# Attention and routed experts on one core: another order of key tiles, products of zeros ahead of the first transposes, and two up products in another place

## The chip, the cores and the metric

The kernel runs on one core of one Trainium2 chip. The time is the device time of one execution in microseconds. The median of three runs of the kernel before is 372.02 us (371.96 to 373.08). The engines are named as the profile names them: PE multiplies matrices (PEld is its loading of weights), DVE works on vectors, ACT evaluates functions, POOL does general work, and SP issues transfers.

## The reference

Two sequences of 512 latents of width 128 attend to 154 context rows each, with 16 heads of 64, and the sum then goes through a layer of 16 routed experts and one shared expert. Cut to what matters here:

```
xn   = layernorm(x)                                  # latents, 2 x 512 x 128
kv   = concat([layernorm(ctx) * gm + bm, layernorm(xn) * gl + bl])   # 154 + 512 keys
q, k, v = lat @ Wq, kv @ Wk, kv @ Wv                 # 16 heads of 64
sim  = where(mask, (q * SCALE) @ k.T, -inf);  out = softmax(sim) @ v
x    = x + out @ Wo
t    = layernorm(x)
s    = sigmoid(t @ gate_w.T) + gate_bias             # 2 of 4 groups, then 4 of 16 experts
y    = sum over chosen experts of weight * (silu(t @ w1.T) * (t @ w3.T)) @ w2.T
out  = x + y + (silu(t @ ws1.T) * (t @ ws3.T)) @ ws2.T
```

## The kernel before, in words

Each engine has a program written out by hand; semaphores alone order them. There is no scheduler.

**Start.** DVE normalises the rows of the first sequence; PE transposes the context (`turn_context`, L890 and L891, into `psS`) and the latents (`turn_latents`, L886, into `psX`); DVE scales them into `kvT` (L572 for the latents, L578 to L581 for the context). PE then makes the first queries (L1135) and the first keys (L1138) from them in one product each of full precision. A product of that kind takes two rows in the trace. ACT copies the keys to `KH` (L408) and the inputs to `kv_hi` (L463), DVE and POOL subtract to get the low parts (`KL` L623, `kv_lo` L339, `wq_lo` L333). PE's `max_scores` (L953) and DVE's reductions (L649) find the maxima of the first pair of heads, and `project_k` (L928 to L930) makes the next pair's keys between them.

**Units.** A unit is a sequence and a pair of heads; there are 16. The 672 key columns of a sequence are cut into six tiles of 128 by `KEY_AT`. The tile at column 0 covers what is left of the context, padding, and columns that the tile at column 32 has as well; those two get a bias per key (`kbias`) that takes away masked and doubled keys. Per unit, PE makes the transposed scores of tile n in `score_tile` (L979, into `psS[n % 2]`), ACT takes the exponential of it (`exp_tile`, L419, into `PR`, with the bias on two tiles), POOL adds the six tiles up (L348, L353), and PE weighs the values with them in the next unit (`weigh_values`, L989). Since there are two score buffers, tile n + 2 waits for the exponential of tile n. Between the tiles PE makes the next unit's `max_scores`; after the last it makes the next unit's keys (`project_k`, into `psS[0]`, which waits for the fifth exponential), the values (`project_v`, L946, into `psS[1]`, which waits for the sixth) and the queries.

**Experts.** In the last unit PE also begins the expert layer of the first sequence. `up(g)` is six products (L910 to L912) for the hidden rows of one pair of experts, `down(g)` a product with w2 (L923). The first `down(0)` writes into the bank from which DVE reads the last unit's output, so it waits for that (`on_done`, set by DVE L640, which follows L629, L631 and L633). `project_out` (L1018) then adds the last unit to the second sequence's rows, DVE adds it up (L663), PE transposes those rows (`turn(1)`, L860), DVE takes their mean and variance (L554), ACT the root (L441, with a load of its table), DVE normalises (L698), PE turns them back (L866) and makes the gate's logits (L874).

Of the kernel before, what the change touches and what calls it, by code (L numbers as in the profile page):

```python
# [14 lines left out]
P = 128  # L15
B, S, D = 2, 512, 128
# [3 lines left out]
UNITS = B * PAIRS  # L20
# [4 lines left out]
RW = 32  # L25
# [2 lines left out]
HALF = KEYS // 2  # L28
KT = 1 + MAIN // P

KEY_AT = [0] + [RW + P * t for t in range(KT - 1)]
C_LAT = RW + P
E_N, INTER = 16, 64
GROUPS, TOPK_GROUPS, TOPK = 4, 2, 4
# [5 lines left out]
NCH = CH + 1  # L40
# [7 lines left out]
def build(nc, ctx, xt, xT, cx, mask, maskT, lngb, wqkv, wo, gate_w, gate_b, w1, w3, w2, ws2, ident, sel, own, out):  # L48
    def sb(name, shape, dt=F32):
        return ctx.enter_context(nc.sbuf_tensor(name, shape, dt))  # L50

    def sem(name):
        return ctx.enter_context(nc.semaphore(name))
# [10 lines left out]
    kbias = sb("kbias", [P, 2, B])  # L64
# [27 lines left out]
    nmw = sb("nmw", [P, QT, 2, DH])  # L92
# [47 lines left out]
    right = [t[:, 512:1024] for t in psX]  # L140
# [10 lines left out]
    var_ready, sd_ready, pre_pe, pre_pool = sem("var_ready"), sem("sd_ready"), sem("pre_pe"), sem("pre_pool")  # L151
# [229 lines left out]
    def _(act):  # L381
# [33 lines left out]
        def exp_tile(u, par, b, n):  # L415

            act.wait_ge(st_done, u * STU + n + 1)
            bias = {0: dict(bias=kbias[:, 1, b:b + 1]), 1: dict(bias=kbias[:, 0, b:b + 1])}.get(n, {})
            nc.scalar.activation(PR[par][:, n, :, :].rearrange("p h s -> p (h s)"), psS[n % 2][:, :], ACT.Exp, scale=SCALE, **bias)\  # L419
                .then_inc(exp_done, 1)  # L420

# [435 lines left out]
    def _(pe):  # L857
# [26 lines left out]
        def turn_latents(b, dst):  # L884
            for t in range(QT):
                last = nc.tensor.transpose(dst[:, P * t:P * t + P], x_tok[:, QT * b + t, :], idf[:, :])  # L886
            last.then_inc(pre_pe, 1)

        def turn_context(b, dst):
            nc.tensor.transpose(dst[:, 0:RW], c_tok[0:RW, b, 1, :], idf[0:RW, 0:RW])  # L890
            nc.tensor.transpose(dst[:, RW:RW + P], c_tok[:, b, 0, :], idf[:, :]).then_inc(pre_pe, 1)  # L891

        def up(g):
            b, c = CHUNKS[g]
            rows = P if c < CH else INTER
            if g >= 2:
                if CHUNKS[g - 2][1] < CH:

                    pe.wait_ge(sil_done, g - 1)
                    pe.wait_ge(h_part, routed(g - 2) + 1)  # L900
                else:

                    pe.wait_ge(h_done, g - 1)
            if g % NCH == 0:

                pe.wait_ge(x2_low, b + 1)
                pe.wait_ge(w13_low, 2)
            for k in range(2):
                dst, cols = up_bank(g, k)[0:rows, :], slice(P * c, P * c + rows)
                nc.tensor.matmul(dst, w13_hi[:, k, cols], x2_hi[:, b, :], start=True, stop=False)  # L910
                nc.tensor.matmul(dst, w13_hi[:, k, cols], x2_lo[:, b, :], start=False, stop=False)  # L911
                last = nc.tensor.matmul(dst, w13_lo[:, k, cols], x2_hi[:, b, :], start=False, stop=True)  # L912
            last.then_inc(up_done, 1)

        def down(g):
            b, c = CHUNKS[g]
            rows = P if c < CH else INTER
            first, last = g % NCH == 0, g % NCH == NCH - 1
            pe.wait_ge(h_done, g + 1)
            if g == 0:  # L920

                pe.wait_ge(on_done, UNITS)
            nc.tensor.matmul(sum_bank(b), w2s[0:rows, c, :], h_tile(g)[0:rows, :], start=first, stop=last)\  # L923
                .then_inc(y_done, 1)
# [18 lines left out]
        def project_v(u, b):  # L943
            pe.wait_ge(ld_v, 16 * (u + 1))
            for t, at in enumerate(KEY_AT):
                last = nc.tensor.matmul(psS[1][:, P * t:P * t + P], kvT[:, b, at:at + P], wv[:, :], start=True, stop=True)  # L946
# [23 lines left out]
        def score_tile(u, par, n):  # L970
            if n >= 2:

                pe.wait_ge(exp_done, u * STU + n - 1)
            cols = slice(KEY_AT[n], KEY_AT[n] + P)
            parts = [(KH[par][:, cols], QH[par]), (KH[par][:, cols], QL[par]), (KL[par][:, cols], QH[par]), (KR[:, :], QR)]
# [38 lines left out]
        def project_out(u):  # L1014

            pe.wait_ge(ld_wo, 16 * (u + 1))
            pe.wait_ge(on_done, u + 1)
            nc.tensor.matmul(out_bank(u), wop[:, :], on[:, :], start=True, stop=True).then_inc(wo_done, 1)  # L1018
# [100 lines left out]
            last_denominators(u, par)  # L1119


        pe.wait_ge(ld_s, 16 * 2)

        pe.wait_ge(rows_normed, 1)
        turn_context(0, psS[1])

        pe.wait_ge(rows_normed, 2)
        turn_latents(0, left[0])

# [47 lines left out]

        for g in range(2, len(CHUNKS)):  # L1180
            up(g)
            if g == 6:
                turn_back(1)
            elif g == 7:
                gate(1)
            if g < NCH + 3:
                down(g - 2)

            if g == 2:

                project_out(UNITS - 1)
            elif g == 3:

                pe.wait_ge(acc_done, UNITS)
                turn(1)
            elif g == COMB_AT:
                turn_comb(1)
            elif g > WEIGH_AT:
                down(g - WEIGH_AT + NCH)
# [53 lines left out]
```

## Time and profile before

| | us |
|---|---|
| median of three runs | 372.02 |
| the profiled execution | 371.98 |
| its span, first to last instruction | 370.2 |
| PE busy | 347.7 (94%) |
| DVE busy | 257.5 (70%) |
| POOL busy | 214.0 (58%) |
| ACT busy | 177.5 (48%) |
| share of PE in the chain that ended last | 85% |
| shares of DVE and ACT in that chain | 6% and 6% |

The span is read in three stages: the start up to some 28 us, sixteen units of 18.3 us each up to some 320 us, and the expert layer to the end. PE's busy share is near one throughout, since it is counted while it waits for its own pipeline too, so that what can be gained is read from the chain of waits and from the idle time that stands behind an instruction in square brackets.

### The profile page before, as it was taken

What the parts mean: (1) busy time and instruction counts of PE and PEld (TensorE: products, weight loads), DVE (VectorE), ACT (ScalarE), POOL (GpSimd) and SP (SyncE); (2) the same over time, 40 slices, a digit from 0 to 9 for tenths busy, and PEclk for the clock granted to TensorE, in tenths of its full rate; (3) what the DMA queues carried; (4) which work ended last, traced back from release to release, by engine and by line L of the source; (5) the groups of instructions that cost most, each with busy time, mean ns of one, the idle gap of its engine ahead of it and who ended that gap; (6) DMA issues with size and microseconds to landing.
All of it is one profiled execution on the core that took longest, in us unless ns stands there. A gap on an engine that the chain in (4) does not pass through costs nothing.

```text
span 370.2 us, 5741 instructions
## 1 busy us (share of the span) xinstructions
PE 347.7 (94%) x2105; PEld 210.6 (57%) x2105; DVE 257.5 (70%) x440; ACT 177.5 (48%) x224; POOL 214.0 (58%) x126
## 2 busy tenths in 40 slices
PE   0679999999999999999999999999999999989996
PEld 0257474747474747474747474747474645456562
DVE  5897885848484848484848484848484856478664
ACT  2158472727272727272727272727272566138230
POOL 3356979876767667676767575858584842500000
PEclk9999999999999999999999999999999999999999
DMA  6610000000000000100000000000000000420062
GB/s 142 211 35 16 7 16 14 18 28 2 28 2 28 2 28 2 28 2 28 2 28 2 28 3 28 4 26 7 9 7 9 7 2 9 160 70 2 4 196 90
DMA packets 13696, 12.32 MB, mean 33 GB/s; under 512 B 2260, under 2 KB 10952, under 8 KB 13672
## 3 DMA queue, kind: packets, MB, share of 16 engines
q1 hardware_dynamic: 13384, 11.92, 10.6%
q8 instruction: 17, 0.28, 0.3%
q10 hardware_dynamic: 288, 0.07, 0.1%
q14 instruction: 7, 0.06, 0.0%
HBM read 11.39 MB, written 0.59 MB: 32 GB/s over the span
## 4 chain that ended last, share of the span: by engine, by line
PE 85%; DVE 6%; ACT 6%; issue 1%; DMA 1%; POOL 1%; DVEq 0%
PE psS L979 22%; PE psX L989 21%; PE psX L953 6%; PE psS L946 5%; ACT PR L419 5%; PE psX L999 4%; PE psX L1018 4%; PE psS L923 3%; PE psX L910 2%; PE psS L928 2%; PE psX L912 2%; PE psX L911 2%; PE psX L967 2%; PE psS L989 1%; PE psS L930 1%; PE psS L929 1%
## 5 line engine op out<-in xcount | busy, mean ns | idle before, releaser
L353 POOL TENSOR_TENSOR SUM<-SUM,PR 128x1024 f32<-128x1024 f32 x62 | 147.2, 2374 | 5.8
L649 DVE TENSOR_REDUCE nm<-psX 128x2 f32<-128x672 f32 x128 | 104.6, 853 | 15.7 <-PE psX L953 14.5
L348 POOL TENSOR_TENSOR SUM<-PR 128x1024 f32<-128x1024 f32 x16 | 38.4, 2397 | 83.4 <-ACT PR L419 71.2
L989 PE MATMUL psX<-PR,V 128*64 128x512 f32 x360 | 83.2, 596 | 0.0
L419 ACT ACTIVATE PR<-psS,kbias 128x1024 f32<-128x1024 f32 x32 | 34.0, 1113 | 93.0 <-PE psS L979 92.9
L419 ACT ACTIVATE PR<-psS 128x1024 f32<-128x1024 f32 x64 | 65.5, 1027 | 12.5 <-PE psS L979 11.5
L629 DVE STREAM_TRANSPOSE dturn<-psX 128x512 f32<-128x512 f32 x15 | 10.8, 717 | 62.7 <-PE psX L999 62.7
L989 PEld LDWEIGHTS psX<-PR,V 128*64 128x64 f32 x360 | 24.6, 137 | 45.2 <-issue 45.2
L953 PE MATMUL psX<-KH,QH 64*128 64x336 f32 x256 | 40.9, 354 | 2.6 <-DVE nm L649 1.1
L979 PE MATMUL psS<-QH,KH 64*128 64x512 f32 x192 | 40.2, 414 | 2.2 <-ACT PR L419 0.2
L953 PEld LDWEIGHTS psX<-KH,QH 64*128 64x128 f32 x256 | 24.0, 184 | 27.0 <-issue 13.2
L979 PE MATMUL psS<-QR,KR 64*128 64x512 f32 x192 | 38.1, 390 | 0.0
L979 PE MATMUL psS<-QH,KL 64*128 64x512 f32 x192 | 38.1, 390 | 0.0
L979 PE MATMUL psS<-QL,KH 64*128 64x512 f32 x192 | 38.0, 390 | 0.0
L658 DVE TENSOR_TENSOR nmw<-nm 128x8 f32<-128x8 f32 x16 | 27.3, 1706 | 0.6
L979 PEld LDWEIGHTS psS<-QH,KH 64*128 64x128 f32 x192 | 18.2, 184 | 10.6 <-ACT PR L419 8.0
L522 ACT ACTIVATE sil<-psX 128x512 f32<-128x512 f32 (+1 forms) x18 | 10.7, 597 | 27.9 <-PE psX L912 27.9
L946 PE MATMUL psS<-wv,kvT 128*128 128x128 f32 x192 | 24.1, 275 | 0.0
L946 PEld LDWEIGHTS psS<-wv,kvT 128*128 128x128 f32 x192 | 23.4, 191 | 0.7 <-issue 0.7
L979 PEld LDWEIGHTS psS<-QR,KR 64*128 64x128 f32 x192 | 18.3, 184 | 4.0
L979 PEld LDWEIGHTS psS<-QH,KL 64*128 64x128 f32 x192 | 18.2, 184 | 4.0
L910 PE MATMUL psX<-x_hi,w_hi 128*128 128x512 f32 (+1 forms) x36 | 18.5, 514 | 0.2
(183 smaller groups left out, 481.3 us busy)
## 6 DMA issues: line engine op xcount, KB each, us to landing
PR<-comb_rows SPq DMA_DIRECT2D x32, 128.0 KB, 3.0
wqk<-in_wqkv SPq DMA_DIRECT2D x16, 128.0 KB, 2.1
wv<-in_wqkv SPq DMA_DIRECT2D x16, 64.0 KB, 1.7
wop<-in_wo SPq DMA_DIRECT2D x16, 64.0 KB, 1.8
w1s<-in_w SPq DMA_DIRECT2D x1, 544.0 KB, 6.1
w3s<-in_w SPq DMA_DIRECT2D x1, 544.0 KB, 7.8
x_tok<-in_xt SPq DMA_DIRECT2D x2, 256.0 KB, 3.5
acc<-in_xT SPq DMA_DIRECT2D x1, 512.0 KB, 8.4
```

The lines of the kernel that those rows point to most:

```text
L348: nc.gpsimd.tensor_tensor(s[:, :, :], pr[:, 0], pr[:, 1], ALU.add).then_inc(sum_step if tiles > 2 else sum_done, 1)
L353: nc.gpsimd.tensor_tensor(s[:, :, :], s[:, :, :], pr[:, t], ALU.add)\
L419: nc.scalar.activation(PR[par][:, n, :, :].rearrange("p h s -> p (h s)"), psS[n % 2][:, :], ACT.Exp, scale=SCALE, **bias)\
L649: nc.vector.tensor_reduce(nm2[:, n // 2, n % 2, :], psX[n % 2][:, :].rearrange("p (h n) -> p h n", h=2)[:, :, 0:HALF], AX.X, ALU.max, nega ...
L658: nc.vector.tensor_tensor(nmw[:, :, :, 0], nm2[:, :, 0, :], nm2[:, :, 1, :], ALU.min).then_inc(joined, 1)
L910: nc.tensor.matmul(dst, w13_hi[:, k, cols], x2_hi[:, b, :], start=True, stop=False)
L946: last = nc.tensor.matmul(psS[1][:, P * t:P * t + P], kvT[:, b, at:at + P], wv[:, :], start=True, stop=True)
L953: last = nc.tensor.matmul(psX[n % 2][:, 512 * h:512 * h + HALF], QH[par][r, P * t:P * t + P], KH[par][r, HALF * a:HALF * a + HALF], start= ...
L979: last = nc.tensor.matmul(psS[n % 2][:, 512 * h:512 * h + S], k[r, :], q[r, :], start=j == 0, stop=j == len(parts) - 1)
L989: last = nc.tensor.matmul(value_bank(u)[cols, :], V[par][:, j, cols], PR[par][:, j, h, :], start=j == 0, stop=j == KT - 1)
L999: last = nc.tensor.matmul(den_bank(u)[DH * h:DH * h + DH, :], ones[:, :], SUM[par][:, h, :], start=True, stop=True)
L1018: nc.tensor.matmul(out_bank(u), wop[:, :], on[:, :], start=True, stop=True).then_inc(wo_done, 1)
```

## The change

Three edits. `KEY_AT` is put in another order, so that the tiles at columns 32 and 0, the two with a bias, come fifth and sixth and not second and first; `exp_tile` picks the bias by the column. Ahead of the first transposes, between them and behind them PE gets products of `nmw`, which POOL has just filled with zeros (L299), into a bank that nobody reads: six of 512 columns, one of 256, and one each of 512 and 384. In the expert loop, `down(0)` and `project_out` of the last unit move from behind `up(2)` to behind `up(3)`.

```
-KEY_AT = [0] + [RW + P * t for t in range(KT - 1)]
+KEY_AT = [RW + P * t for t in range(1, KT - 1)] + [RW, 0]
...
-            bias = {0: dict(bias=kbias[:, 1, b:b + 1]), 1: dict(bias=kbias[:, 0, b:b + 1])}.get(n, {})
+            bias = {0: dict(bias=kbias[:, 1, b:b + 1]), RW: dict(bias=kbias[:, 0, b:b + 1])}.get(KEY_AT[n], {})
...
+        pe.wait_ge(pre_pool, 6)
+        zeros = nmw[:, :, :, :].rearrange("p t h d -> p (t h d)")
+
+        def idle_products(widths):
+            for n in widths:
+                nc.tensor.matmul(right[1][:, 0:n], zeros[:, 0:P], zeros[:, 0:n], start=True, stop=True)
+
+        idle_products((S,) * 6)
         pe.wait_ge(ld_s, 16 * 2)
 
         pe.wait_ge(rows_normed, 1)
         turn_context(0, psS[1])
+        idle_products((2 * P,))
 
         pe.wait_ge(rows_normed, 2)
         turn_latents(0, left[0])
+        idle_products((S, 3 * P))
...
         for g in range(2, len(CHUNKS)):
             up(g)
+            if g == 3:
+                down(0)
+                project_out(UNITS - 1)
             if g == 6:
                 turn_back(1)
             elif g == 7:
                 gate(1)
-            if g < NCH + 3:
+            if 3 <= g < NCH + 3:
                 down(g - 2)
 
-            if g == 2:
-
-                project_out(UNITS - 1)
-            elif g == 3:
+            if g == 3:
 
                 pe.wait_ge(acc_done, UNITS)
                 turn(1)
```

On ACT, in the first unit (the others are alike), between the copy of the row maxima and the copies of the expert weights:

```order
 L425 ACTIVATE QR<-psX 128x512
 L468 ACTIVATE wq_hi<-wqk 128x256
+L419 ACTIVATE PR<-psS 128x1024 x4
 L419 ACTIVATE PR<-psS,kbias 128x1024 x2
-L419 ACTIVATE PR<-psS 128x1024 x4
 L484 ACTIVATE w_hi<-w1s 128x1088
```

The two exponentials with a bias have moved from the front of the six to the end.

On PE, at the start of its program up to the first keys (`nmw` holds zeros):

```order
 L856 UNCONDITIONAL_BRANCH
+L1128 MATMUL psX<-nmw 128x512 x6
 L890 MATMUL psS<-idf,c_tok 128x32
 L891 MATMUL psS<-idf,c_tok 128x128
+L1128 MATMUL psX<-nmw 128x256
 L886 MATMUL psX<-idf,x_tok 128x128 x4
+L1128 MATMUL psX<-nmw 128x512
+L1128 MATMUL psX<-nmw 128x384
-L1135 MATMUL psX<-kvT,wqk 128x512
-L1138 MATMUL psS<-kvT,wqk 128x336 x2
+L1146 MATMUL psX<-kvT,wqk 128x512
+L1149 MATMUL psS<-kvT,wqk 128x336 x2
```

Nine products are new; the first queries and keys stay in place (L1146 and L1149 now).

On PE, in the expert loop from the last product of `up(2)` to `turn(1)`, in the kernel before:

```order
L912 MATMUL psX<-x_hi,w_lo 128x512
L923 MATMUL psS<-hT,w2s 128x512
L1018 MATMUL psS<-on,wop 128x512
L910 MATMUL psX<-x_hi,w_hi 128x512
L911 MATMUL psX<-x_lo,w_hi 128x512
L912 MATMUL psX<-x_hi,w_lo 128x512
L910 MATMUL psX<-x_hi,w_hi 128x512
L911 MATMUL psX<-x_lo,w_hi 128x512
L912 MATMUL psX<-x_hi,w_lo 128x512
L923 MATMUL psS<-hT,w2s 128x512
L860 MATMUL psS<-idf,acc 128x128 x4
```

And the same place in the changed kernel:

```order
L912 MATMUL psX<-x_hi,w_lo 128x512
L910 MATMUL psX<-x_hi,w_hi 128x512
L911 MATMUL psX<-x_lo,w_hi 128x512
L912 MATMUL psX<-x_hi,w_lo 128x512
L910 MATMUL psX<-x_hi,w_hi 128x512
L911 MATMUL psX<-x_lo,w_hi 128x512
L912 MATMUL psX<-x_hi,w_lo 128x512
L923 MATMUL psS<-hT,w2s 128x512
L1018 MATMUL psS<-on,wop 128x512
L923 MATMUL psS<-hT,w2s 128x512
L860 MATMUL psS<-idf,acc 128x128 x4
```

The six products of `up(3)` stand ahead of `down(0)` and `project_out` now; `down(1)` and `turn(1)` follow those directly.

## Rows read from the trace of the kernel before

**Rows 1.** Page, costliest groups: the exponentials; count, busy, mean ns, idle before.

```profile
L419 ACT ACTIVATE PR<-psS,kbias 128x1024 f32<-128x1024 f32 x32 | 34.0, 1113 | 93.0 <-PE psS L979 92.9
L419 ACT ACTIVATE PR<-psS 128x1024 f32<-128x1024 f32 x64 | 65.5, 1027 | 12.5 <-PE psS L979 11.5
```

**Rows 2.** Chain of waits, 174.4 to 183.5 us: start, length, what.

```profile
175.78 1.12 ACT PR L419
...
176.94 1.18 PE psS L979 x6
```

**Rows 3.** Waits of PEld: us in total, times, longest.

```profile
PEld psS L979 <- ACT PR L419: 8.0, 16, 0.6
```

**Rows 4.** Timeline of ACT, 175 to 184.5 us: start, length, [idle before].

```profile
175.78 2.12 ACT L419 ACTIVATE PR<-psS,kbias 128x1024 f32<-128x1024 f32 x2 [6.54 <-PE psS L979]
180.63 2.14 ACT L419 ACTIVATE PR<-psS 128x1024 f32<-128x1024 f32 x2 [0.18 <-PE psS L979]
```

**Rows 5.** Timeline of PEld, 181 to 184 us.

```profile
182.93 1.24 PEld L946 LDWEIGHTS psS<-wv,kvT 128*128 128x128 f32 x10
```

**Rows 6.** Timeline of PE, 9 to 29 us.

```profile
9.91 0.28 PE L890 MATMUL psS<-idf,c_tok 32*128 32x32 f32 x1 [9.91 <-DVE c_tok L567]
...
11.06 1.12 PE L886 MATMUL psX<-idf,x_tok 128*128 128x128 f32 x4 [0.46 <-DVE x_tok L567]
13.44 2.07 PE L1135 MATMUL psX<-kvT,wqk 128*128 128x512 f32 x2 [1.27 <-DVE kvT L572]
15.31 2.49 PE L1138 MATMUL psS<-kvT,wqk 128*128 128x336 f32 x4
18.71 0.57 PE L953 MATMUL psX<-KH,QH 64*128 64x336 f32 x4 [0.91 <-ACT KH L408]
...
21.75 0.39 PE L928 MATMUL psS<-kv_hi,wq_hi 128*128 128x336 f32 x1 [0.29 <-POOL wq_lo L333]
...
26.61 0.63 PE L886 MATMUL psX<-idf,x_tok 128*128 128x128 f32 x4
```

**Rows 7.** Busy time by windows: PE, PEld, DVE, ACT, POOL, granted clock, DMA, GB/s.

```profile
13.00:16.00 3.00, 2.56 (x4) 1.09 (x5) 2.44 (x8) 0.54 (x2) 2.41 (x3) 1.00 0.80 236
```

**Rows 8.** Timeline of POOL, 0 to 29 us.

```profile
1.24 0.52 POOL L299 MEMSET nmw<- 128x512 f32 x1
...
13.59 3.34 POOL L327 TENSOR_SCALAR x_tok<-x_tok,mv,sd 128x128 f32<-128x128 f32 x4 [5.35 <-DVE sd L562]
```

**Rows 9.** Timeline of DVE, 9 to 29 us.

```profile
12.62 0.77 DVE L572 TENSOR_SCALAR kvT<-psX,gb 128x512 f32<-128x512 f32 x1
...
14.76 0.37 DVE L581 TENSOR_TENSOR kvT<-kvT,lat 128x160 f32<-128x160 f32 x1
...
17.87 0.38 DVE L557 BATCH_NORM_AGGREGATE mv<-stats 128x2 f32<-128x6 f32 x4
18.60 0.86 DVE L623 TENSOR_TENSOR KL<-psS,KH 128x672 fp32r<-128x672 f32 x1 [0.34 <-ACT KH L408]
...
23.31 3.15 DVE L649 TENSOR_REDUCE nm<-psX 128x2 f32<-128x672 f32 x4 [0.47 <-PE psX L953]
```

**Rows 10.** Timeline of PE, 320 to 332 us.

```profile
325.39 1.10 PE L923 MATMUL psS<-hT,w2s 128*128 128x512 f32 x2 [1.09 <-DVE on L640]
```

**Rows 11.** Chain of waits, 318 to 331 us.

```profile
326.49 0.86 PE psS L1018 x2
...
329.59 0.44 PE psS L860 x4
```

**Rows 12.** Timeline of DVE, 320 to 336 us.

```profile
327.38 0.69 DVE L663 TENSOR_TENSOR acc<-acc,psS 128x512 f32<-128x512 f32 x1 [0.81 <-PE psS L1018]
...
330.16 0.88 DVE L554 BATCH_NORM_STATS2 stats<-psS 128x6 f32<-128x128 f32 x4
```

**Rows 13.** Timeline of ACT, 320 to 345 us.

```profile
331.46 0.60 ACT L522 ACTIVATE sil<-psX 128x512 f32<-128x512 f32 x1 [2.10 <-PE psX L912]
332.08 1.28 ACT L441 ACT_TABLE_LOAD   x1
```

## The prediction

> **What bounds the kernel now.** I read the chain of waits first, then for each of the three edits the timeline of the engine that waits there. The chain is PE's for most of the span; what else stands in it is short and recurs. In the middle of the span it leaves PE once per unit, for the exponential of the first key tile: 1.12 us on ACT from 175.78, after which PE takes up the third tile at 176.94 [rows 2]. The waits of PEld say that this happens 16 times for 8.0 us, half a microsecond each [rows 3]. At the start PE is the slow one: its first products take 2.07 and 2.49 us [rows 6], and DVE and ACT wait for them. In the expert layer PE stands still for 1.09 us ahead of `down(0)`, which waits for DVE's last output [rows 10]. Each edit aims at one of these places, so each is summed by itself.
>
> **Key tiles with a bias last.** An exponential with a bias takes 1.113 us, one without 1.027 [rows 1]; the difference is 0.086. The first exponential of a unit is on the chain, and PE is released as soon as it ends, so a tile without a bias there releases PE 0.086 us earlier. Fifteen units have this wait on the first tile. In the sixteenth wait, in the last unit, the tile is the third, which has no bias now either; that unit gains nothing. What follows in a unit (the maxima of DVE, the later tiles) hangs on PE's third tile and moves with it.
>
> The two biases don't go away; they stand at the fifth and sixth tile, and `project_v` waits for the sixth. In the trace the last two exponentials take 2.14 us from 180.63 [rows 4] and end at 182.77; PEld takes up `project_v` at 182.93 [rows 5]. The biased pair at the unit's front, back to back, takes 2.12 [rows 4], so two of 1.113 overlap by 0.11. Two unbiased ones back to back would take 1.95, so the pair at 180.63 holds some 0.19 us in which ACT waited for PE. The fifth may become 0.086 longer inside that. The sixth then starts 0.086 earlier with PE, lasts 0.086 longer, and ends at 182.77 as before, while `project_v` is ready for it at 182.84. That leaves 0.07 for a semaphore, which takes 0.04 elsewhere (PE follows at 176.94 an exponential that ended at 176.90 [rows 2]). So the gain holds, by 0.03 us. If instead both biases add up, the sixth ends at 182.86, PE goes on at 182.90 and not at 182.84, and 0.03 of each 0.086 is left. The ends are 15 x 0.03 = 0.5 and 15 x 0.086 = 1.3; a loss is excluded, since even the serial case keeps something. I take 1.2, near the upper end, because the pair's 2.14 shows the slack, and give away 0.1 for units in which it is smaller.
>
> **Products of zeros.** PE's rows are slow up to 17.80 and not from 18.71. The granted clock reads 1.00 in 13 to 16 us [rows 7], so that column doesn't show it; the rows do. Four rows of 336 columns take 2.49 us [rows 6], less 0.2 of lead-in 0.57 each; two rows of 512 columns take 0.86 later [rows 11], which is 0.28 for 336. That is the lower of the engine's two levels (1.2 GHz) against the higher (2.4). Ahead of the rise PE had worked without a gap from 13.44 to 17.80, and little before.
>
> The six products can start when `nmw` is zeroed, at 1.76 [rows 8]. One takes two rows of 512: 1.75 us at the lower level (2 x 0.57 x 512/336), 0.86 at the higher. If the level rises as far into them as it did into the work from 13.44 on, at 17.80 to 18.71, they end between 9.2 and 9.7. The context's transposes start at 9.91 [rows 6], so they don't wait; products of 256 and of 896 columns (0.43 and 1.5 at the higher level) fit behind 9.9 + 0.6 and behind 11.06 + 0.6 and end at 13.2, ahead of the 13.44 at which the queries' product starts. Even an end at 11 instead of 9.5 would cost nothing: DVE takes the latents at 12.62, straight behind its own work [rows 9].
>
> At the higher level the queries are done at 14.5 and not 15.5. The keys' product can't start earlier, as its input is ready at 15.13 (14.76 + 0.37 [rows 9]), but it ends at 15.25 + 1.13 + 0.2 = 16.6 and not at 17.8. Of these 1.2 us DVE can use only part: ahead of `KL` at 18.60 it has statistics that end at 18.25 [rows 9], since POOL's rows for them are ready at 16.93 (13.59 + 3.34 [rows 8]). `KL` and the first maxima come 0.33 earlier (its idle time before it was 0.34). Next `project_k` stands between the maxima on PE. It waited 0.29 for POOL's `wq_lo` [rows 6]; that hangs on the keys' product through three copies and comes some 1.2 us earlier, so this wait goes too. Together 0.33 + 0.29 = 0.62. DVE's maxima from 23.31 on run without a gap into the first unit, after an idle time of 0.47 [rows 9], so the gain can reach 0.33 + 0.47 = 0.8. The lower end is the case of a level that doesn't rise in time, among the rivals. I take 0.6.
>
> The Trainium skill, in "TensorE: Matmul & The Clock Gate", Part 4 on transposes, says that the full clock doesn't engage for transposes, as they don't count as work. Four transposes take 1.12 us at 11.06 and 0.63 at 26.61 [rows 6], so here they do run at the higher level once it is there; whether they hold it no row shows. By that rule the few transposes and short products after 9.9 could let the level fall before 13.44, and the start would give nothing: a rival below.
>
> **Two up products ahead of `down(0)`.** PE's idle 1.09 us goes, and so does the lead-in of the first row behind it: `down(0)` takes 1.10 in the chain and the product behind it 0.86 [rows 10, 11], which is 0.24. `up(3)` needs the banks of `up(1)`, which DVE has freed before it turns to the last unit's output, so it starts where PE fell idle, at 324.30 (325.39 - 1.09), and ends 1.38 later, at 325.7 (before, it lay between `project_out`, which ends at 326.49 + 0.86 = 327.35, and `down(1)`, 0.86 ahead of `turn(1)` at 329.59 [rows 11]); the output that released PE at 325.39 is ready by then. `down(0)`, `project_out` and `down(1)` follow at 0.86 each up to 328.27, and `turn(1)` comes at 328.27 and not 329.59 [rows 11]: 1.32 earlier. It waits for DVE's addition, which follows `project_out`; that ends 0.07 later than before, so the addition, 327.38 + 0.69 [rows 12], ends at 328.13, still in time.
>
> What is late next is DVE. The next chunk's two steps of 0.7 follow the addition and end at 329.56, so the statistics (330.16 before [rows 12]) come only 0.6 earlier. But the root of the variance waits on ACT behind an activation which hangs on PE, at 331.46, with the table's load at 332.08 [rows 13]; that comes 1.32 earlier, and with statistics done at some 330.9 (329.56 + 0.88 + 0.4 for their sum), the load starts there, 1.16 earlier. The normalised rows are there at 334.1, while PE is busy with `up(6)` up to 334.6. So PE keeps its 1.32, and the gate, the weights' way through memory and the end follow from PE. The ends: 0.6 if DVE's order decides after all, 1.33 if nothing does, and below nothing only the 0.07 by which `project_out` ends later. I take 1.3.
>
> **Sum.** The profiled execution took 371.98 us, 1.78 more than its span, and is 0.04 below the median. 1.2 + 0.6 + 1.3 = 3.1 us less gives 368.9. None of it lies beside another part: the first is in the units, the second ahead of them, the third behind them.
>
> **Rivals.**
> *The sixth exponential becomes the wait.* The 0.03 us above is small; if it is missing in most units, 0.5 comes from the tiles and not 1.2: 369.6. Against it: the pair's slack in rows 4.
> *The start gives nothing*, because the level falls between the products and 13.44, or rises at the same moment whatever runs before: 369.5. For it: the page's rule and a gap-free stretch before the rise. Against it: PE paused for 0.91 us ahead of 18.71 [rows 6] and still ran at the higher level.
> *DVE sets the pace in the expert layer*: 0.6 there: 369.6.
> *All three shrink*, so that the change hardly does what it says: 0.5 + 0 + 0.6 gives 370.9.
> *Products of zeros don't raise the level: slower.* Then six of 1.75 end at 12.3, the context's transposes (0.7), 256 columns (0.87), the latents' transposes (1.12) and 896 columns (3.06) end at 18.1, the queries at 20.2 and the keys at 22.5 in place of 17.8. With 4.7 lost and 2.5 gained the time is 374.2. It decides as soon as more than 2.5 is lost at the start. For it: no row of before shows such a product by itself. Against it: PE at the start was slow after idling, whatever its data. The Trainium skill, same page, Part 1, "What's actually happening", has the clock follow how busy the engine has been and names no values; by that the products raise it, and no run here shows it yet.
>
> **Chances.** The forecast, 368.3 to 369.4 with its own bounds: 0.60. The sixth exponential 0.11, the start 0.12, DVE 0.05, all three 0.06, slower 0.06. A measurement of this kernel tells about 0.3%, 1.1 us, from no change. Faster by more (below 370.9) are the first four: 0.88; the case at 370.9 is no change, 0.06; slower 0.06. The range begins at 368.0: every part at its upper end gives 368.5, and runs of one kernel lie up to 1 us apart (371.96 to 373.08), of which I take half. It ends at 370.4, which takes in each rival that comes alone but the slower one.
>
> **What would show it.** Right: rows at the start of 0.43 per 512 columns at 13.44 and a keys' product that ends near 16.6; the third tile of a unit 0.086 us earlier behind its first exponential, each unit shorter by 0.08, and no wait of `project_v` for ACT; no idle time ahead of `down(0)`, and `turn(1)` 4.0 us after `up(2)` ends and not 5.3. Wrong: first rows of 1.0 us still at 13.44, a late first transpose, a new wait of PEld at L946, or a unit as long as before.

## The result, and the profile after

The changed kernel takes 368.54 us (median of four executions, 368.46 to 368.73). The kernel before, on the same chip, takes 371.99 us (371.94 to 373.08). The ratio is 0.9889, with a 95% interval of 0.987 to 0.9908; the quotient of the two medians would be 0.9907. The medians differ by 3.45 us, and the two profiled executions by 3.25 (371.98 to 368.73); their spans are 370.2 and 366.9 us. Executions of one kernel fall into groups some 1.3 us apart, also within these comparisons; the experiments below are read by these groups, with the mean granted clock of each execution beside them.

**The tiles.** First the page's groups of the exponentials (count, busy us, mean ns, idle before), against [rows 1]:

```profile
L419 ACT ACTIVATE PR<-psS 128x1024 f32<-128x1024 f32 x64 | 64.0, 1026 | 102.5 <-PE psS L979 102.4
L419 ACT ACTIVATE PR<-psS,kbias 128x1024 f32<-128x1024 f32 x32 | 35.3, 1117 | 3.3 <-PE psS L979 3.3
```

The biased tiles are as many as before and nearly as long (1117 and 1113 ns). What has changed is which group has the idle time ahead of it: 92.9 us stood before the biased ones, since a unit began with them; now 102.4 stand before the plain ones. The wait of PEld for the exponential (us in total, times, longest) answers to [rows 3]:

```profile
PEld psS L979 <- ACT PR L419: 6.8, 17, 0.6
```

It was 8.0 us in 16 waits; one more short one has come and 1.2 us are gone. One unit on ACT (start, length, idle before), against [rows 4]:

```profile
174.25 1.96 ACT L419 ACTIVATE PR<-psS 128x1024 f32<-128x1024 f32 x2 [6.54 <-PE psS L979]
...
179.04 2.19 ACT L419 ACTIVATE PR<-psS,kbias 128x1024 f32<-128x1024 f32 x2 [0.21 <-PE psS L979]
```

The pair at the unit's end, biased now, takes 2.19 and not 2.14, and ends at 181.23. PEld, against [rows 5], waits for the first exponential and comes to the values' product without a bracket, that is without a wait:

```profile
175.33 0.19 PEld L979 LDWEIGHTS psS<-QH,KH 64*128 64x128 f32 x2 [0.39 <-ACT PR L419]
...
181.33 1.46 PEld L946 LDWEIGHTS psS<-wv,kvT 128*128 128x128 f32 x12
```

**The start.** PE's timeline, 0 to 29 us (x: instructions in a row), against [rows 6]:

```profile
1.81 7.76 PE L1128 MATMUL psX<-nmw 128*128 128x512 f32 x12 [1.81 <-POOL nmw L299]
9.89 0.21 PE L890 MATMUL psS<-idf,c_tok 32*128 32x32 f32 x1 [0.32 <-DVE c_tok L567]
...
11.03 0.66 PE L886 MATMUL psX<-idf,x_tok 128*128 128x128 f32 x4 [0.24 <-DVE x_tok L567]
11.53 1.67 PE L1128 MATMUL psX<-nmw 128*128 128x512 f32 x4
13.42 1.13 PE L1146 MATMUL psX<-kvT,wqk 128*128 128x512 f32 x2 [0.22 <-DVE kvT L572]
15.17 1.40 PE L1149 MATMUL psS<-kvT,wqk 128*128 128x336 f32 x4 [0.62 <-DVE kvT L581]
...
20.90 0.42 PE L928 MATMUL psS<-kv_hi,wq_hi 128*128 128x336 f32 x1
...
23.41 0.42 PE L953 MATMUL psX<-KH,QH 64*128 64x336 f32 x2 [0.80 <-DVE nm L649]
24.17 0.42 PE L953 MATMUL psX<-KH,QH 64*128 64x336 f32 x2 [0.34 <-DVE nm L649]
24.93 0.50 PE L928 MATMUL psX<-kv_hi,wq_hi 128*128 128x512 f32 x1 [0.34 <-DVE nm L649]
...
27.36 0.42 PE L953 MATMUL psX<-KH,QH 64*128 64x336 f32 x2 [0.51 <-DVE QL L617]
```

Six products of zeros in twelve rows end at 9.57. The queries take 1.13 us where they took 2.07, the keys 1.40 where they took 2.49, and end at 16.57 and not at 17.80. `project_k` at 20.90 has no wait left. DVE, against [rows 9]:

```profile
18.15 0.82 DVE L623 TENSOR_TENSOR KL<-psS,KH 128x672 fp32r<-128x672 f32 x1
18.89 1.61 DVE L649 TENSOR_REDUCE nm<-psX 128x2 f32<-128x672 f32 x2
...
22.49 3.15 DVE L649 TENSOR_REDUCE nm<-psX 128x2 f32<-128x672 f32 x4 [0.40 <-PE psX L953]
```

`KL` starts at 18.15 and not at 18.60, the last four maxima of the start at 22.49 and not at 23.31. The units' first product (`max_scores`) starts at 27.36; in the chain of before it starts at 28.18.

**The expert layer.** The chain of waits from `down(0)` on (start, length, what), against [rows 10, 11]:

```profile
323.51 0.86 PE psS L923 x2
324.37 0.86 PE psS L1018 x2
325.23 0.86 PE psS L923 x2
326.09 0.58 PE psS L860 x4
```

Nothing stands between the products now. `turn(1)` comes at 326.09 and not at 329.59, but takes 0.58 and not 0.44. Its weight load shows why (timeline of PEld), as does the addition ahead of it on DVE, against [rows 12]:

```profile
326.00 0.42 PEld L860 LDWEIGHTS psS<-idf,acc 128*128 128x128 f32 x4 [0.75 <-DVE acc L663]
```

```profile
325.27 0.69 DVE L663 TENSOR_TENSOR acc<-acc,psS 128x512 f32<-128x512 f32 x1 [0.90 <-PE psS L1018]
```

The addition ends at 325.96, 0.13 ahead of PE's row at 326.09, but PEld needs it earlier: it starts this load at 326.00, 0.09 ahead of PE's row, where in the kernel before it started it at 329.00, 0.59 ahead of 329.59. The load of the root's table starts at 328.72 on ACT, 3.36 earlier than in [rows 13].

**The ledger by the two traces.** Three rows of the chain divide the span: the units' first product, the values' product of the fifteenth unit, and the last addition. Before:

```profile
28.18 0.42 PE psX L953 x2
...
294.08 1.34 PE psS L946 x12
...
367.11 0.69 DVE acc L817
```

And after, where the first of the three is at 27.36:

```profile
291.91 1.34 PE psS L946 x12
...
363.75 0.69 DVE acc L817
```

The first product comes 0.82 us earlier. The values' product comes 2.17 earlier, so the units give 1.35. The last unit gives 0.02 (its end, that is `up(2)`'s, 324.30 to 322.11). The last addition comes 3.36 earlier, so the expert layer gives 1.17. The sum, 3.36, is the difference of the spans (3.3).

### The profile page after: what moved, and what is told of

The parts are those of the page before. It is cut to its first block, busy times and chain, and to the rows that moved or that the text cites. A ratio compares the mean times of both kernels' runs of the same rounds, so it can differ in the third digit from the quotient of the medians.

```text
span 366.9 us, 5777 instructions
## 1 busy us (share of the span) xinstructions
PE 354.9 (97%) x2123; PEld 213.1 (58%) x2123; DVE 256.3 (70%) x440; ACT 177.4 (48%) x224; POOL 214.0 (58%) x126
## 3 DMA queue, kind: packets, MB, share of 16 engines
q1 hardware_dynamic: 13384, 11.92, 10.8%
## 4 chain that ended last, share of the span: by engine, by line
PE 84%; DVE 6%; ACT 3%; DMA 2%; SPq 2%; issue 1%; POOL 1%; DVEq 0%
PE psS L979 24%; PE psX L989 22%; PE psX L953 7%; PE psS L946 5%; PE psX L999 4%; PE psX L1018 4%; PE psS L923 2%; ACT PR L419 2%; SPq L282 2%; PE psS L928 2%; PE psX L967 2%; DVE nm L649 2%; PE psS L989 1%; PE psX L910 1%; PE psS L929 1%; PE psS L930 1%
## 5 line engine op out<-in xcount | busy, mean ns | idle before, releaser
L419 ACT ACTIVATE PR<-psS 128x1024 f32<-128x1024 f32 x64 | 64.0, 1026 | 102.5 <-PE psS L979 102.4
L419 ACT ACTIVATE PR<-psS,kbias 128x1024 f32<-128x1024 f32 x32 | 35.3, 1117 | 3.3 <-PE psS L979 3.3
L658 DVE TENSOR_TENSOR nmw<-nm 128x8 f32<-128x8 f32 x16 | 26.1, 1632 | 0.6
L979 PEld LDWEIGHTS psS<-QL,KH 64*128 64x128 f32 x192 | 18.2, 185 | 0.7
```

Source lines behind the costliest of these rows:

```text
L658: nc.vector.tensor_tensor(nmw[:, :, :, 0], nm2[:, :, 0, :], nm2[:, :, 1, :], ALU.min).then_inc(joined, 1)
L979: last = nc.tensor.matmul(psS[n % 2][:, 512 * h:512 * h + S], k[r, :], q[r, :], start=j == 0, stop=j == len(parts) - 1)
```

## The experiments

Four groups ran on four chips, each group with runs of the kernel before beside it. Edits are shown against the kernel named.

### Each edit alone, and all three

Against before; each diff shows the part of the change that the kernel keeps, cut to its main lines, and the rest is as before. Tiles alone (the bias is picked by the column, as in the change):

```
-KEY_AT = [0] + [RW + P * t for t in range(KT - 1)]
+KEY_AT = [RW + P * t for t in range(1, KT - 1)] + [RW, 0]
```

> Only the key tiles are put in the other order; no products of zeros, the expert loop as before. Theory (each part pays in its own place, and the tiles pay 0.09 us in each of fifteen units): 1.3 to 1.4 us faster than before, unit for unit 0.09 us, the start and the expert layer unchanged. Rival (the parts lean on one another, and the units were shorter because they began in another phase of POOL and DVE after the faster start): clearly under 1.2, near the 0.5 at which both biases add up at the sixth exponential.

Zeros alone:

```
+        idle_products((S,) * 6)
         pe.wait_ge(ld_s, 16 * 2)
...
+        idle_products((2 * P,))
...
+        idle_products((S, 3 * P))
```

> Only the products of zeros are added. Theory: 0.8 us faster, all of it gained before the first score tile, units and expert layer as before. Rival of the forecast (DVE's idle 0.33 and PE's 0.29 are all that can go): 0.6. Rival that parts lean on one another: the gain at the first score tile is given back in the first unit and the time is within 0.3 of before.

Up products alone:

```
+            if g == 3:
+                down(0)
+                project_out(UNITS - 1)
...
-            if g < NCH + 3:
+            if 3 <= g < NCH + 3:
...
-            if g == 2:
-                project_out(UNITS - 1)
```

> Only the two up products are moved ahead of the first down product. Theory: 1.2 us faster; PE's idle 1.09 and the lead-in of 0.24 go, and turn(1) gives back 0.14 because DVE's addition comes a little after down(1). Rival (DVE's order decides in the expert layer): 0.6 faster. If the three single gains add up to 3.3 to 3.4 and to the gain of all three, nothing is shared between them.

All three (the changed kernel once more):

> All three parts, the changed kernel again, beside the single parts on one chip. Theory: 3.3 to 3.5 us faster, the sum of the three. Rival (parts lean on one another): the sum of the three single gains differs from it by more than 0.4.

| kernel | median (range), executions | ratio to before, 95% |
|---|---|---|
| before | 372.86 (371.13 to 374.27), 29 | |
| tiles | 370.56 (370.08 to 371.92), 12 | 0.9957, 0.9939 to 0.9974 |
| zeros | 372.33 (371.03 to 373.07), 12 | 0.9994, 0.9978 to 1.001 |
| up products | 371.84 (370.32 to 373.05), 12 | 0.9972, 0.9952 to 0.9992 |
| all three | 368.62 (368.49 to 368.73), 6 | 0.9895, 0.9875 to 0.9916 |

By medians nothing adds up, since the kernels spread differently. The lower group of tiles (eight executions, 370.08 to 370.63) and of up products (five, 370.32 to 370.77) stand some 1.3 us below the lower group of before (fourteen, 371.13 to 372.04), middle to middle, as expected of both. Zeros has three executions at 371.03 to 371.30, some 0.7 below the same middle, and nine at 372.28 to 373.07; the nine have a mean granted clock of 0.991 to 0.995, the three of 0.999 or 1.0. All three together lie 3.1 below that middle, and the lower groups of the single parts add up to 3.3, so the parts don't lean on one another by more than 0.2. So the start's gain is there and something that goes with the clock takes it away again in most executions. What and where was open.

The profiled executions of the three, all with the clock at 1.0, show the parts without any grouping. From the units' first product to the fifteenth unit's values it is 265.90 us in before, 264.56 in tiles alone, 265.93 in zeros and 265.94 in up products. From `up(2)`'s first row to the last addition it is 44.46, 44.46, 44.48 and 43.27. So the tiles give 1.34 in the units and nothing behind them, the up products 1.19 behind the units and nothing in them, as in all three together (1.35 and 1.17).

### Which of the products of zeros does it

Against before, only the six ahead of the context's transposes:

```
+        idle_products((S,) * 6)
         pe.wait_ge(ld_s, 16 * 2)
```

> The kernel before with the six products of zeros ahead of the first transposes, and none of the later ones. Theory A (the level that the six have raised is still there at 13.4, since PE had pauses of 0.9 us before without losing it): the queries' product takes 1.1 us, the keys' ends near 16.6, 0.8 us faster. Theory B (transposes don't count as work, so the level has fallen again by 13.4): the queries' product takes 2.07 us as before, and the time is within 0.2 of before.

It took 371.98 us (371.40 to 373.36, 10 executions; before 371.86, 371.45 to 373.42, 31 executions; ratio 1.0001, 0.9982 to 1.002). The windows of its profiled execution (busy us of PE, PEld, DVE, ACT, POOL, then the granted clock) and PE's timeline:

```profile
10.00:12.00 2.00, 0.89 (x5) 0.46 (x5) 2.00 (x10) 0.00 (x0) 0.00 (x0) 1.00 0.98 342
12.00:14.00 2.00, 0.72 (x1) 0.50 (x2) 1.79 (x10) 0.30 (x1) 0.57 (x1) 0.77 0.77 249
14.00:16.00 2.00, 2.00 (x4) 0.75 (x3) 1.45 (x5) 0.60 (x1) 2.00 (x4) 0.50 0.57 167
```

```profile
1.81 7.62 PE L1127 MATMUL psX<-nmw 128*128 128x512 f32 x12 [1.81 <-POOL nmw L299]
...
10.90 0.66 PE L886 MATMUL psX<-idf,x_tok 128*128 128x128 f32 x4 [0.67 <-DVE x_tok L567]
13.28 2.07 PE L1143 MATMUL psX<-kvT,wqk 128*128 128x512 f32 x2 [1.73 <-DVE kvT L572]
15.15 2.00 PE L1146 MATMUL psS<-kvT,wqk 128*128 128x336 f32 x4
```

The six products raise the level: the four latents' transposes behind them take 0.66 and not 1.12, so transposes do run at the higher level here. But the granted clock falls to half, 1.2 GHz of 2.4, while PE has transposes and idle time alone (between 9.43 and 13.28), and the queries take 2.07 us again. Without the products in between, the six are worth nothing by the median. That is the rival *the start gives nothing*, true by the median of the six products alone; in the profiled execution the keys still take 2.00 and not 2.49 us. By the Trainium skill ("TensorE: Matmul & The Clock Gate", Part 4 on transposes) transposes don't count as work in the same way as products; the fall here agrees with that, but PE was idle for part of that time as well, and this run doesn't tell the two apart.

The other three alone (256 columns behind the context's transposes, 512 and 384 behind the latents'):

```
         turn_context(0, psS[1])
+        idle_products((2 * P,))
...
         turn_latents(0, left[0])
+        idle_products((S, 3 * P))
```

> The kernel before with the three later products of zeros (256 columns, then 512 and 384), and not the six ahead of the first transposes. Theory (the six raise the level, the later ones alone come too late): the 256 columns take 0.9 us and the 896 some 3 us at the lower level, the queries' product starts 1.5 to 2 us later than 13.4; the level rises a little earlier in return; 0.5 to 2 us slower than before. Rival (the later three are what matters): 0.6 to 0.8 faster, as with all nine.

It took 371.92 (371.09 to 373.25, 10; ratio 1.0006, 0.9986 to 1.0025). The expected loss isn't there, so this expectation was wrong. PE's timeline:

```profile
11.92 2.90 PE L1127 MATMUL psX<-nmw 128*128 128x512 f32 x4
14.65 1.02 PE L1144 MATMUL psX<-kvT,wqk 128*128 128x512 f32 x2
15.51 1.29 PE L1147 MATMUL psS<-kvT,wqk 128*128 128x336 f32 x4
```

The products run at the lower level and push the queries to 14.65, but by then the level has risen, and the keys end at 16.8, 0.2 behind the changed kernel's 16.57. So the three later products alone raise the level in time here, and the six are not needed for that. Five executions lie at 371.09 to 371.32 with the clock at 0.999 or 1.0, five at 372.52 to 373.25 with 0.994 or 0.995. The profiled one, at 372.52, shows where the clock goes:

```profile
24.00:26.00 2.00, 1.49 (x5) 1.06 (x6) 1.90 (x5) 0.00 (x0) 0.00 (x0) 0.66 0.00 0
26.00:28.00 2.00, 2.00 (x10) 1.69 (x8) 1.46 (x3) 0.60 (x1) 0.00 (x0) 0.50 0.00 0
28.00:30.00 2.00, 1.57 (x12) 1.17 (x12) 1.51 (x2) 0.90 (x2) 0.74 (x1) 0.99 0.00 0
```

The granted clock falls to half at some 25 us and is back at 28.

### Which of the moved tiles does it

Against before (the bias is picked by column in both). The biased tile at column 0 stays first, the other goes last:

```
-KEY_AT = [0] + [RW + P * t for t in range(KT - 1)]
+KEY_AT = [0] + [RW + P * t for t in range(1, KT - 1)] + [RW]
```

> Only the key tiles: the tile at column 0 first, the four without a bias, and the tile at column 32 last. Theory (only the first exponential of a unit is on the chain): the same time as before, within 0.2, although the second exponential is shorter. Rival (both exponentials at the front count, through ACT's order or POOL's earlier start): half the tiles' gain, 0.6 to 0.7 faster.

The first tile has no bias; the biased ones are the second and the last:

```
+KEY_AT = [RW + P, RW] + [RW + P * t for t in range(2, KT - 1)] + [0]
```

> Only the key tiles: one without a bias first, the tile at column 32 second, three without a bias, the tile at column 0 last. Theory (only the first counts): 1.3 to 1.4 us faster, as with both at the end. Rival (both count): 0.6 to 0.7 faster.

With the bias still on the first tile: 372.46 (371.37 to 374.24, 10; ratio 1.0007, 0.9987 to 1.0028), no gain. With it on the second and the last: 370.66 (370.36 to 372.22, 10; ratio 0.9977, 0.9959 to 0.9995), six executions at 370.36 to 370.70 as with tiles alone. So only the first exponential counts, and the second may have a bias or not. The profiled execution of the first of the two, at 374.24, is one without products of zeros, and it has the fall too:

```profile
24.96 0.65 PE L953 MATMUL psX<-KH,QH 64*128 64x336 f32 x2 [0.34 <-DVE nm L649]
25.73 0.80 PE L928 MATMUL psX<-kv_hi,wq_hi 128*128 128x512 f32 x1
```

These rows take 0.42 and 0.50 in the changed kernel (24.17 and 24.93 above). So a kernel with the start of before has the fall as well.

### Where the fall lies, and the order ahead of `turn(1)`

A group on a further chip (before 373.05, 371.71 to 374.24, 23 executions). The first is the changed kernel with the two products ahead of `up(4)` swapped:

```
             if g == 3:
-                down(0)
                 project_out(UNITS - 1)
+                down(0)
```

> The changed kernel with project_out of the last unit ahead of down(0), behind the same up(3). Theory (turn(1) waits 0.14 us for DVE's addition, which waits for project_out): the addition comes 0.86 us earlier, turn(1) follows down(1) without a gap, 0.14 less than the changed kernel, about 368.4. Rival (the gap in front of turn(1) is hidden by what follows): the same as the changed kernel.

It took 369.12 (368.46 to 371.07, 6; ratio 0.9911, 0.9889 to 0.9933): three executions at 368.46 to 368.62 with the clock at 1.0, three at 369.62 to 371.07 with 0.991 to 0.995. The profiled one, at 371.07, has the fall at 25 to 33 us; what follows lies far behind that. The chain around `turn(1)`:

```profile
326.87 1.72 PE psS L923 x4
328.59 0.44 PE psS L860 x4
```

`turn(1)` takes 0.44 again, so the 0.14 of the changed kernel was the addition's wait. From `up(2)`'s first row to the last addition it is 43.14 us (322.96 to 366.10) and 43.30 in the changed kernel (320.45 to 363.75). The times can't tell 0.16 us: 368.46 to 368.62 here with the clock at 1.0, 368.46 to 368.73 for the changed kernel.

Zeros alone again, to catch an execution with the fall in a trace:

> The products of zeros alone once more, for a trace: its runs were of two lengths, 371.0 at a mean granted clock of 1.0 and 372.3 at 0.995. Theory (TensorE's level falls for some microseconds in a stretch with waits): a window with a granted clock of 0.5 to 0.9 in the expert layer, where PE still stands idle ahead of down(0), since the start is the same as in the changed kernel. Rival: that window lies in the start, at 24 to 32 us, as in the kernels that begin without the six products.

It took 371.16 us at a clock of 1.0, so it doesn't have the fall and decides nothing. Tiles and zeros, and zeros and up products, each without the third part:

> Key tiles and products of zeros, the expert loop as before. Theory (the level falls in the expert layer unless the up products are moved): 370.0 where it doesn't fall, 371.1 to 371.3 where it does, in most runs. Rival (it falls at the start, whatever the expert loop does): the same two lengths, and the changed kernel would have shown them too.

> Products of zeros and the moved up products, the key tiles as before. Theory: 369.9 in every run, with a granted clock of 1.0 throughout, as the changed kernel. Rival (the shorter units matter for the level): two lengths, 369.9 and 371.2.

Tiles with zeros took 371.01 (369.61 to 371.43, 10; ratio 0.9947, 0.9928 to 0.9966): four executions at 369.61 to 369.93 with the clock at 1.0, six at 371.00 to 371.43 at 0.995. Zeros with up products took 370.69 (369.86 to 371.40, 10; ratio 0.995, 0.9932 to 0.9968): five at 369.86 to 370.15, five at 371.24 to 371.40 at 0.995. That the fall lies in the expert layer, ahead of `down(0)`, is refuted: without that wait the kernel has it too (zeros with up products, where 369.9 in every execution was expected), and the profiled execution of tiles with zeros (371.02) has it where the others have it:

```profile
26.00:28.00 2.00, 2.00 (x11) 1.52 (x9) 1.74 (x3) 0.60 (x1) 0.00 (x0) 0.50 0.00 0
```

### Filling PE's waits between 22.6 and 25 us

Ahead of the fall PE waits three times for DVE's maxima, 0.80, 0.34 and 0.34 us (the rows at 23.41, 24.17 and 24.93 above). The changed kernel with the values' product of the first unit spread into these waits, and five identity products, which are overwritten later, in its old place (`first_values` makes the values' products of the tiles named):

```
-        project_v(0, 0)
...
+        first_values((0,))
+        for _ in range(5):
+            nc.tensor.matmul(psS[1][:, P:2 * P], idf[:, :], idf[:, :], start=True, stop=True)
...
-        next_max(0, 0, range(4, 2 * QT))
+        next_max(0, 0, (4, 5))
+        first_values((1, 2, 3))
+        next_max(0, 0, (6,))
+        first_values((4,))
+        next_max(0, 0, (7,))
+        first_values((5,)).then_inc(v_done, 1)
```

> The changed kernel with the first unit's six value products spread: one stays ahead of the second maxima, with five products of the identity in the place of the others (into the same bank, later written over), three go ahead of the seventh max_scores, one ahead of the eighth and one behind it, where PE waited 0.80, 0.34 and 0.34 us for DVE. Theory (the level falls at 25 to 32 us since PE waits so much from 22.6 to 25; in the changed kernel too, in some executions): a granted clock of 1.0 there in every execution, all times within 0.4 of each other at 368.6. Rival (the level falls for another reason): some executions at 369.8 and a mean clock of 0.995 as in the others with this start.

The changed kernel as it is, beside it:

> The changed kernel once more, unchanged, for more executions. Theory (its start is that of the kernels whose level fell in half of their executions, and the ten so far were spared by chance): some executions at 369.8 with a mean clock of 0.995, the others at 368.6. Rival (something in the whole keeps the level): all within 0.3 of 368.6.

Both steps, the filling and `project_out` first:

> The same spread value products and project_out of the last unit ahead of down(0): 0.1 to 0.2 less than with the spread value products alone, 368.4 to 368.5 in every execution. Rival: no less than those.

The kernel before with the filling:

> The kernel before with the spread value products and nothing else. Theory: the executions of the kernel before at 373.0 and more are those in which the level falls at 25 to 32 us; they go, and what is left lies at 371.2 to 372.1. Rival (they come from how late the level first rises): executions at 373 remain.

| kernel | median (range), executions | ratio to before, 95% |
|---|---|---|
| before | 372.07 (371.30 to 374.32), 20 | |
| changed, filled | 368.58 (368.48 to 368.74), 6 | 0.9896, 0.987 to 0.9921 |
| changed | 370.08 (368.50 to 371.20), 9 | 0.9933, 0.991 to 0.9956 |
| changed, filled, `project_out` first | 368.52 (368.34 to 368.66), 6 | 0.9894, 0.9869 to 0.9919 |
| before, filled | 371.98 (371.70 to 373.62), 10 | 0.9996, 0.9977 to 1.0015 |

The changed kernel now shows the fall: two executions at 368.50 and 368.72 have the clock at 1.0, seven at 369.42 to 371.20 have 0.990 to 0.995. Its profiled execution (369.42 us), windows and PE:

```profile
22.00:24.00 2.00, 0.85 (x6) 0.40 (x4) 1.96 (x3) 1.12 (x2) 1.37 (x2) 0.96 0.00 0
24.00:26.00 2.00, 1.81 (x6) 1.12 (x5) 1.90 (x4) 0.00 (x0) 0.00 (x0) 0.50 0.00 0
26.00:28.00 2.00, 1.97 (x11) 1.56 (x9) 1.47 (x3) 0.95 (x2) 0.00 (x0) 0.69 0.00 0
```

```profile
22.95 0.42 PE L953 MATMUL psX<-KH,QH 64*128 64x336 f32 x2 [0.80 <-DVE nm L649]
23.72 0.57 PE L953 MATMUL psX<-KH,QH 64*128 64x336 f32 x2 [0.35 <-DVE nm L649]
24.48 0.79 PE L928 MATMUL psX<-kv_hi,wq_hi 128*128 128x512 f32 x1 [0.19 <-DVE nm L649]
```

With the waits filled, PE is busy for all of these windows and the clock stays:

```profile
22.00:24.00 2.00, 2.00 (x14) 1.43 (x14) 1.59 (x3) 0.73 (x1) 1.86 (x3) 1.00 0.01 5
24.00:26.00 2.00, 2.00 (x11) 1.26 (x11) 1.90 (x5) 0.83 (x2) 0.00 (x0) 1.00 0.00 0
```

All twelve filled executions of the changed kernel lie between 368.34 and 368.74, with the clock at 0.999 or 1.0; of the nine unfilled ones two do. The theory of the waits holds for the changed kernel. But the waits alone don't decide. Zeros alone, profiled at 371.05 with the clock at 1.0, waits just as long and keeps the clock:

```profile
22.00:24.00 2.00, 0.86 (x8) 0.36 (x8) 1.68 (x3) 1.40 (x2) 1.65 (x3) 1.00 0.04 12
```

What decides between two executions with the same waits is open.

The filled kernels take 1.5 and 1.56 us less than the changed one by medians on this chip, and are the fastest tried. The whole of that is the clock: the two unfilled executions without the fall, 368.50 and 368.72, are as fast as the filled ones. Which of the two filled kernels is faster, 0.06 apart where 0.1 to 0.2 was expected, can't be told.

For the kernel before the theory failed: the executions at 373.0 and more were to go, and two of ten, at 373.23 and 373.62, remain with the clock at 1.0 and 0.999. That no filled one has a lower clock says little here, as only two of the twenty unfilled have one (0.991 and 0.995). Such long ones with an undiminished mean clock are in every kernel with the old start that was run a dozen times (tiles alone 2 of 12, up products alone 5 of 12) and in none of the 80 executions of the kernels with the three late products of zeros. A first rise of the level that comes later in some executions would explain both. That the rise comes at different moments is in the traces: in the five profiled executions with the old start and no fall (before, tiles, up products, the bias on the second and last tile, before filled) the keys' product takes 2.49, 2.49, 2.29, 2.26 and 2.11 us, and the units' first product starts at 28.18, 28.13, 27.84, 27.80 and 27.77. But that is 0.4 us and not 1.3, and no execution of the long group was profiled, so the rest stays argued.

## Why the prediction was right or wrong

**Direction and the three places were right. Two steps failed: the zeros' term was too small (0.6, measured 0.82), and the spread of the kernel before (1.1 us between its three runs) was put into the range by half and into the sum not at all.** The runs show long executions of that kernel in every group (15 of 29 in the first), some with the fall of the clock, which no term held; why the others are long stays open. For the three terms, 1.2, 0.6 and 1.3, the traces give 1.35, 0.82 and 1.17, together 3.3 and not 3.1. The median, 368.54, is 0.36 under the forecast and within its own bounds; the ratio, 0.9889 of 372.02, stands for 367.9, just under the range.

- *The tiles, 1.2.* The chain's first exponential is shorter and PE follows it, 0.09 us in each of fifteen units and 0.02 in the last: 1.35, a little above the upper bound, 15 x 0.086. The page of after has 1117 and 1026 ns, a difference of 0.091 and not 0.086, and 15 of those are 1.37. The sixth exponential was the doubt. The pair at the end does take longer, by 0.05, less than the two biases' 0.17, as argued from its slack, and `project_v` has no wait for it. So the rival of the sixth exponential is refuted by the unit itself, and the two kernels with other orders show that the first tile alone counts.
- *The zeros, 0.6.* **This is the step that was mis-sized.** Products of zeros raise the level, so the slower rival falls. The keys end at 16.57, as worked out (16.6). `KL` comes 0.45 earlier and not 0.33: its idle time of 0.34 is gone, the statistics ahead of it start 0.02 earlier, and it overlaps their end by 0.08. The first two maxima so come 0.48 earlier (19.37 to 18.89). The next two come 0.71 earlier (21.21 to 20.50), because a gap of 0.23 between the two pairs closes, which the prediction didn't list. `project_k`'s wait goes as expected, and the last four, which follow it, come 0.82 earlier, their idle time down from 0.47 to 0.40. The prediction named 0.8 as what the gain could reach and took 0.6; that 0.8 is nearly what came is luck, since it was to come out of the idle 0.47, of which 0.07 went. And 0.82 is the difference of two executions: with the old start and no fall the units' first product lies at 27.77 to 28.18, with all nine products and no fall at 27.19 to 27.41 (seven traces), so that the zeros give 0.4 to 1.0, and the prediction read its rows in the latest of the old starts.
- *What the prediction had no term for* is the fall of the level behind the start. It was weighed only ahead of 13.44 (the rival that the start gives nothing), where the three late products prevent it; it comes from 24 us on, in part of the executions, in before and after alike. It moves a time by 0.7 to 2.7 us, up to twice the largest term. In the changed kernel none of the first ten executions had it, and seven of the nine on a further chip did. So 0.9889 and 0.9933 are both ratios of this kernel; the work moved is worth 3.3 us, and the rest is how many executions of either kernel were long. Why one chip's executions have the fall and another's don't stays open.
- *The range.* The ratio stands for 4.1 us, the interval for 3.4 to 4.8, and the work moved for 3.3 by the traces. The 0.8 between is not work: one of the four executions of before was at 373.08, and against the middle of the other three (371.96) the changed kernel is 3.4 faster. Such long ones are part of that kernel, which one trace at 371.98 doesn't hold. The range went half of the spread of 1.1 us below the largest sum, without a reason for the half.
- *The up products, 1.3.* `turn(1)` came 1.31 earlier against the end of `up(2)`, as worked out (1.32). 0.14 went back because the addition, "still in time" for the product, was too late for PEld, which had always loaded ahead. The prediction compared its end, 0.14 ahead, with the product's start and not with the load's. `project_out` first takes that back. DVE didn't set the pace: the table's load came 3.36 earlier, 2.19 of it already there at the end of `up(2)`, so 1.17 by this part, where 1.16 was worked out.
- *The rivals.* The sixth exponential, DVE in the expert layer and the slower one are refuted. The start that gives nothing is refuted in the executions with the clock at 1.0, and by medians true of zeros alone (ratio 0.9994), for another reason than the one given. That all three shrink is refuted by each trace.

## What to carry to other kernels

A bias on an instruction of the chain costs its 0.09 us once per unit, and moving it to a place with slack takes it off: look for the instruction whose end releases the bounding engine. When asking whether an input is in time, look at the load that runs ahead of a product and not only at the product. Where executions of one kernel fall into groups, profile one of each group before believing a difference of medians: here the groups lie 1.3 us apart, as much as a whole edit is worth. Filling PE's three short waits (1.48 us together) with work that was due anyway took 1.5 us off the median on one chip, although nothing behind them came earlier: it kept the clock up.

## What the runs showed of the hardware that was not expected

- TensorE's granted clock fell to half (1.2 GHz of 2.4) for some microseconds at 24 to 32 us, in part of the executions of one kernel on one chip, although the longest wait of PE ahead of it was 0.80 us. Ahead of the fall PE had been busy 0.85 of 2.00 us (22 to 24 us, changed kernel); filled, it was busy 2.00 of 2.00 (profiled execution), and the clock fell in none of twelve. But it was also busy only 0.86 of 2.00 in an execution of zeros alone that kept the clock. Against the two of the changed kernel on that chip with the clock at 1.0, those with 0.994 or 0.995 are 0.7 to 1.7 us longer, those with 0.990 or 0.991 1.9 to 2.7.
- Products of zeros raise the level. Six of 512 columns take 7.76 us together; at 0.86 each with the level up and twice that before, some three of them ran at the lower one (an estimate from these rows).
- The granted clock of a window reads 1.00 ahead of the first rise, where rows take twice as long; only durations show it there ([rows 7], and the 2.90 us for the four rows at 11.92 with the three late products, against 1.67).
